# A graph-attention and mixture-of-experts kernel: one gathered tile in 32 is looked up by TensorE instead

## The edit

All projected rows stay in SBUF too (`h_here`, 20 blocks); with the helper buffers they take the place of 32 tiles of the ring, which has 96 tiles now. The tile numbers of the sources are also stored as a table `s_tab`. For 23 of the 664 tiles (three of the first phase, one of every other) nothing is gathered: VectorE compares the tile's sources with the node numbers (one-hot, two halves of 10 blocks), TensorE multiplies the 20 one-hot blocks with the 20 blocks of rows, and ScalarE copies the sum from PSUM into the ring. Buffers of the early and late stages are laid out anew.

```diff
-    RING = 128
+    RING = 96
+    SPACE = 128
     AHEAD = 80
...
+    LOOK = [[NPH_ * PH + n for n in at] for NPH_, at in enumerate(
+        [(29, 30, 31), (31,)] + [(31,)] * (NPH - 3) + [(23,)])]
+    LOOKS = [t for tiles in LOOK for t in tiles]
+    FIRST_LOOKS = len(LOOK[0]) + len(LOOK[1])
...
+    def slot(t):
+        return (t + PH) % RING
...
+        h_here = early(NB * MW).rearrange("p (b w) -> p b w", b=NB)
+        src_oh = early(NB * P).rearrange("p (u b e) -> p u b e", u=2, b=NB // 2)
+        SR = 4
+        src_row = early(SR * P).rearrange("p (u e) -> p u e", u=SR)
...
                 sp.dma_start(h_tab[2 * i * P:(2 * i + 2) * P, :].rearrange("(b p) f -> p b f", p=P),
-                             h_stage[:, i % 2, :, :]).then_inc(h_stored[i % 2], 16)
+                             h_here[:, 2 * i:2 * i + 2, :]).then_inc(h_stored[i % 2], 16)
...
+            def load_sources(q):
+                if q >= SR:
+                    sp.wait_ge(src_oh_made, 2 * (q - SR + 1))
+                sp.dma_start(src_row[:, q % SR, :], s_tab[LOOKS[q], :].partition_broadcast(P))\
+                  .then_inc(src_in[q % SR], 16)
...
             for f in range(2, NPH):
                 load_chain(f)
                 load_X(f)
+                load_sources(FIRST_LOOKS + f - 2)
...
+                if t in LOOKS:
+                    continue
                 pool.indirect_dma_start(
-                    out=ring[:, t % RING, :], out_offset=None, in_=h_tab,
+                    out=ring[:, slot(t), :], out_offset=None, in_=h_tab,
...
+            def look_up(q):
+
+                if q:
+                    pe.wait_ge(looked, q)
+                if q > FIRST_LOOKS:
+                    pe.wait_ge(fac_used, q - FIRST_LOOKS)
+                for u in range(2):
+                    pe.wait_ge(src_oh_made, 2 * q + u + 1)
+                    for b in range(NB // 2):
+                        pe.matmul(found, src_oh[:, u, b, :], h_here[:, u * (NB // 2) + b, :],
+                                  start=(u == 0 and b == 0), stop=(u == 1 and b == NB // 2 - 1))
+                    pe.drain().then_inc(half_used, 1)
+
+            pe.wait_ge(lay_copied, 4)
+            for q in range(FIRST_LOOKS):
+                look_up(q)
...
                 batch(n + 2)
                 if f < NPH - 2:
+                    look_up(FIRST_LOOKS + f)
                     factor(f + 1)
                 batch(n + 3)
...
+            def keep(q):
+                act.wait_ge(half_used, 2 * q + 2)
+                act.activation(ring[:, slot(LOOKS[q]), :], found, ACT.Copy).then_inc(looked, 1)
...
                 exponents(f + 1)
+                keep(FIRST_LOOKS + f)
                 one_hots(n + 4)
...
+            def source_lanes(q):
+                v.wait_ge(src_in[q % SR], 16 * (q // SR + 1))
+                for u in range(2):
+                    if q:
+                        v.wait_ge(half_used, 2 * (q - 1) + u + 1)
+                    v.tensor_tensor(src_oh[:, u, :, :],
+                                    src_row[:, q % SR, :].unsqueeze(1).broadcast_to([P, NB // 2, P]),
+                                    node_id[:, u * (NB // 2):(u + 1) * (NB // 2)].unsqueeze(2)
+                                    .broadcast_to([P, NB // 2, P]), ALU.is_equal).then_inc(src_oh_made, 1)
...
+                v.wait_ge(looked, sum(len(LOOK[g]) for g in range(f + 1)))
...
+
+            for q in range(FIRST_LOOKS):
+                source_lanes(q)
...
                 flush(n)
                 if f < NPH - 2:
+                    source_lanes(FIRST_LOOKS + f)
                     weights(f + 1)
```

More of the change, by code:

```diff
@@ L71, in gat_moe_kernel @@
     PB = PH // BT
+    LOOK = [[NPH_ * PH + n for n in at] for NPH_, at in enumerate(
+        [(29, 30, 31), (31,)] + [(31,)] * (NPH - 3) + [(23,)])]
+    LOOKS = [t for tiles in LOOK for t in tiles]
+    FIRST_LOOKS = len(LOOK[0]) + len(LOOK[1])
+    assert LOOKS[-1] == NT - 1
     assert NT % BT == 0 and CHUNKS * P == E and RING % PH == 0 and H * PH == P
@@ L86, in gat_moe_kernel @@
     ds_tab = nc.dram_tensor("ds_tab", (CHUNKS, 2 * P), i32).ap()
+    s_tab = nc.dram_tensor("s_tab", (TABT, P), fp32).ap()
     rs_tab = nc.dram_tensor("rs_tab", (TABT, P), fp32).ap()
@@ L105, in gat_moe_kernel @@
         bank = [psum[:, i, :] for i in range(8)]
-        ring = sb("ring", [P, RING, MW])
-        ring_flat = ring[:, :, :].rearrange("p s w -> p (s w)")
+        space = sb("space", [P, SPACE, MW])
+        ring = space[:, 0:RING, :]
+        ring_flat = space[:, :, :].rearrange("p s w -> p (s w)")
         used = [0]
@@ L120, in gat_moe_kernel @@
         xT0 = early(4 * F).rearrange("p (u b k n) -> p u b k n", u=2, b=2, k=KF)
-        h_stage = early(4 * MW).rearrange("p (u b f) -> p u b f", u=2, b=2)
         wide = HF + 2 * H
@@ L129, in gat_moe_kernel @@
         ends_f = early(1)
-        drow = early(NB * RL, i32).rearrange("p (u j) -> p u j", u=NB)
         brow = early(RL, i32)
@@ L143, in gat_moe_kernel @@
         st0 = early(NB * 6).rearrange("p (b s) -> p b s", s=6)
-        mean, rstd, sm1, sm2, qn, node_id, node_half = (early(NB) for _ in range(7))
+        mean, rstd, sm1, sm2, qn, node_half = (early(NB) for _ in range(6))
         qi = early(NB, i32)
@@ L156, in gat_moe_kernel @@
         cmp_o = early(TG * NB).rearrange("p (g b) -> p g b", g=TG)
-        assert used[0] <= RING * MW, used
+        assert used[0] <= SPACE * MW - NB * RL, used
+        used[0] = SPACE * MW - NB * RL
+        assert used[0] <= RING * MW
+        drow = early(NB * RL, i32).rearrange("p (u j) -> p u j", u=NB)
+        used[0] = RING * MW
+        h_here = early(NB * MW).rearrange("p (b w) -> p b w", b=NB)
+        src_oh = early(NB * P).rearrange("p (u b e) -> p u b e", u=2, b=NB // 2)
+        SR = 4
+        src_row = early(SR * P).rearrange("p (u e) -> p u e", u=SR)
+        assert used[0] <= SPACE * MW, used
         srcP = sb("srcP", [P, NPH * PH], i32)
@@ L181, in gat_moe_kernel @@
         spos = sb("spos", [P, NB], i32)
+        node_id = sb("node_id", [P, NB])[:, :]
         e_node = sb("e_node", [P, NB, 2 * H])
@@ L235, in gat_moe_kernel @@
         n_blk, n_incl, n_excl = late(NE), late(NE), late(NE)
-        assert (NPH - 1) * PH % RING == 0 and used[0] <= PH * MW
+        assert slot((NPH - 1) * PH) == 0 and slot((NPH - 2) * PH) == 2 * PH and used[0] <= PH * MW
         used[0] = PH * MW
@@ L239, in gat_moe_kernel @@
         x_again = x_again_flat.rearrange("p (b f) -> p b f", b=NB)
-        w1_all = late(NE * KF * HID).rearrange("p (e w) -> p e w", e=NE)
-        FREED = (RING - PH) * MW
+        FREED = 2 * PH * MW
         assert used[0] <= FREED
@@ L244, in gat_moe_kernel @@
         w2_all = late(NE * FC * F).rearrange("p (e c f) -> p e c f", e=NE, c=FC)
+        assert FREED <= used[0]
         raw_off = late(NB * NE).rearrange("p (b e) -> p b e", e=NE)
@@ L261, in gat_moe_kernel @@
         node_ix, dest_ix = late(NH, i32), late(NH, i32)
+        assert used[0] <= RING * MW, used
+        used[0] = RING * MW
+        w1_all = late(NE * KF * HID).rearrange("p (e w) -> p e w", e=NE)
         parts = [0]
@@ L316, in gat_moe_kernel @@
         z_ready, ex_ready = sem("z_ready"), sem("ex_ready")
+        src_oh_made, half_used, looked = (
+            sem(n) for n in ("src_oh_made", "half_used", "looked"))
+        src_in = [sem(f"src_in{u}") for u in range(SR)]
         squared, oh_made = sem("squared"), sem("oh_made")
@@ L319, in gat_moe_kernel @@
         soft = bank[6]
+        found = bank[6][:, 2 * H:2 * H + MW]
         sums = [bank[i] for i in range(6)]
@@ L341, in gat_moe_kernel @@
         y_put = [sem(f"y_put{u}") for u in range(YB)]
-        yA_in = [sem(f"yA_in{n}") for n in range(NB // OUT_SET)]
-        yB_in = [sem(f"yB_in{n}") for n in range(NB // OUT_SET)]
+        y_in = [sem(f"y_in{n}") for n in range(NB // OUT_SET)]
         combined = sem("combined")
@@ L387, in _ @@
                     sp.dma_start(rs_tab.rearrange("(g p) e -> p g e", p=P), RS_rows).then_inc(rs_stored, 16)
+                    sp.dma_start(s_tab.rearrange("(g p) e -> p g e", p=P), s_f).then_inc(rs_stored, 16)
                     sp.wait_ge(row_made, 1)
@@ L394, in _ @@
                                      flags[:, n, :, :]).then_inc(chain_put, 16)
-            sp.wait_ge(rs_stored, 16)
+            sp.wait_ge(rs_stored, 32)
             rs_parts = rs_tab[0:NPH * PH, :].rearrange("(f t) (i r) -> i t f r", t=PH, i=SUB)
@@ L414, in load_X @@
                       .then_inc(X_in[f % 2], 16)
+            def load_sources(q):
[4 more added lines that the diff above has]
+            for q in range(FIRST_LOOKS):
+                load_sources(q)
             sp.wait_ge(chain_put, 48)
@@ L468, in _ @@
                 whole = min(hi, NB - 1)
-                sp.dma_start(yA[:, lo:whole, :], rows_of(ys_tab, 0, lo, whole)).then_inc(yA_in[n], 16)
-            sp.dma_start(yA[0:LASTB, NB - 1, :], ys_tab[full:N, :]).then_inc(yA_in[-1], 16)
```

(38 more changed lines are left out.)

## The computation

```python
# x (2500, 256), src and dst (80000,), dst sorted; H = 4 heads of 64 columns
def gnn(x, src, dst, W, a_src, a_dst):
    h = einsum('nf,hfo->nho', x, W)
    e_s, e_d = einsum('nho,ho->nh', h, a_src), einsum('nho,ho->nh', h, a_dst)
    scores = leaky_relu(e_s[src] + e_d[dst], 0.2)
    m = segment_max(scores, dst, 2500)
    ex = exp(scores - m[dst])
    alpha = ex / maximum(segment_sum(ex, dst, 2500)[dst], 1e-9)
    return relu(segment_sum(alpha[:, :, None] * h[src], dst, 2500)).reshape(2500, 256)
x = x + gnn(layernorm(x), src, dst, ...)
x = x + ffn(layernorm(x), ...)      # 8 experts, top 2, 256 -> 512 -> 256, gelu
```

## Baseline

| what | value |
|---|---|
| time, median of 3 runs (lowest to highest) | 1379.98 us (1376.22 to 1380.4) |
| the profiled execution, its own time | 1378.28 us |
| its span | 1376.5 us |
| busy TensorE matmul / weight load | 706.0 (51%) / 529.2 (38%) us |
| busy VectorE / ScalarE / GpSimd | 748.0 (54%) / 430.7 (31%) / 771.4 (56%) us |
| gathers into the ring (line 530) | 664, 632.1 us busy |
| products on the ring (line 637) | 1328 records, 434.8 us busy |

### Profiler output for the unedited kernel

The page is one execution under the profiler, slowest core; times in us unless marked ns, Lnnn a source line. Parts: engine busy times, 40 slices in busy tenths (PEclk is TensorE's granted clock), DMA queues, the critical chain, the costliest instruction groups (busy, mean ns, idle before and its releaser), DMA issues.

```text
span 1376.5 us, 11297 instructions
## 1 busy us (share of the span) xinstructions
PE 706.0 (51%) x2540; PEld 529.2 (38%) x2540; DVE 748.0 (54%) x1860; ACT 430.7 (31%) x1137; POOL 771.4 (56%) x821
## 2 busy tenths in 40 slices
PE   0620114554543445444454543445446658999990
PEld 0520113343432334333343432333334555776770
DVE  6511224674565546654675555545658785444445
ACT  3440204331442233324341342234324253222220
POOL 6567756666666666666676666666660003444430
PEclk9965556677677776777777777777779657999995
DMA  8353323333333333333333333333338221121117
GB/s 293 127 112 106 107 81 96 90 92 97 97 100 96 96 96 93 96 96 96 93 99 97 96 95 93 98 97 93 97 89 269 83 77 47 63 67 64 65 47 235
DMA packets 78788, 142.20 MB, mean 103 GB/s; under 512 B 22113, under 2 KB 50243, under 8 KB 78595
## 3 DMA queue, kind: packets, MB, share of 16 engines
q0 software_dynamic: 38992, 108.47, 27.9%
q1 hardware_dynamic: 37147, 30.44, 7.2%
q10 hardware_dynamic: 2584, 2.56, 0.6%
HBM read 125.57 MB, written 16.48 MB: 103 GB/s over the span
## 4 chain that ended last, share of the span: by engine, by line
issue 32%; DVE 18%; PE 17%; PEldq 15%; PEld 12%; another core or an unknown queue 2%; DMA 2%; ACT 1%; POOL 1%; DVEq 1%; SPq 0%; POOLq 0%; ACTq 0%
PEldq L639 14%; PEld psum L637 11%; PE psum L727 6%; PE psum L749 6%; DVE acc L1122 3%; PE psum L739 1%; PE psum L588 1%; DVE links L1152 1%; POOL ring L502 1%; DVE C L1162 1%; PE psum L679 1%; PE psum L716 1%; DVE acc L1469 1%; DVE acc L1470 1%
## 5 line engine op out<-in xcount | busy, mean ns | idle before, releaser
L530 POOL DMA_INDIRECT ring<-h_tab,srcP x664 | 632.1, 952 | 310.2 <-issue 190.4
L637 PE MATMUL psum<-ring,shared 128*128 128x260 f32 x1328 | 434.8, 496 | 483.7 <-issue 413.2
L637 PEld LDWEIGHTS psum<-ring,shared 128*128 128x128 f32 x1328 | 326.7, 254 | 581.6 <-issue 461.7
L1122 DVE TENSOR_TENSOR acc<-acc,psum 128x260 f32 x332 | 140.5, 423 | 296.7 <-PEq L639 238.0
L836 ACT ACTIVATE shared<-iota_f,Dcol 128x128 f32<-128x128 f32 x664 | 202.2, 386 | 170.9 <-PEq L639 148.4
L1209 DVE TENSOR_TENSOR ring<-ring,psum 128x2048 f32<-128x2048 f32 x83 | 189.8, 2287 | 37.8 <-remote 32.0
L854 ACT ACTIVATE Ex<-Z 128x128 f32<-128x128 f32 x21 | 6.5, 309 | 455.8 <-issue 306.7
L540 POOL DMA_INDIRECT ring<-z_tab,ring x47 | 45.5, 967 | 136.4 <-DVEq L1422 122.4
L841 ACT ACTIVATE shared<-shared,ones 128x1024 f32<-128x1024 f32 x83 | 95.3, 1148 | 38.5 <-remote 33.5
L938 ACT ACTIVATE RS_all<-psum,tail_consts 128x128 f32<-128x128 f32 x188 | 53.7, 369 | 145.5 <-PE psum L739 132.2
L546 POOL DMA_INDIRECT ys_tab<-shared,ring x47 | 45.9, 976 | 94.1 <-DVE shared L1445 94.1
(11 more groups left out here) (293 smaller groups left out, 678.2 us busy)
## 6 DMA issues: line engine op xcount, KB each, us to landing
ring<-h_tab,srcP POOLq DMA_INDIRECT x664
ring<-in_L_ffn_W SPq DMA_DIRECT2D x16, 512.0 KB, 9.7
h_tab<-ring SPq DMA_DIRECT2D x10, 260.0 KB
ring<-in_x SPq DMA_DIRECT2D x1, 2432.0 KB
z_tab<-ring SPq DMA_DIRECT2D x2, 1024.0 KB, 4.4
ring<-ys_tab SPq DMA_DIRECT2D x4, 512.0 KB, 9.0
ring<-ys_tab ACTq DMA_DIRECT2D x4, 512.0 KB, 9.7
out<-acc SPq DMA_DIRECT2D x4, 512.0 KB
```

Of the source, the lines that this page charges most:

```text
L530: pool.indirect_dma_start(out=ring[:, t % RING, :], out_offset=None, in_=h_tab, in_offset=bass.IndirectOffsetOnAxis(ap=srcP[:, t:t + 1], a ...
L637: pe.matmul(sums[G_at % NSUM][:, 0:MW], dst_oh[:, n % OHB, 2 * g + r, :], ring[:, t % RING, :], start=(r == 0), stop=(r == 1))
L1122: v.tensor_tensor(a, a, sums[(n * GB + g) % NSUM][:, 0:MW], ALU.add).then_inc(flushed, 1)
```

## Timing with the edit

Change in run time: +4.7%.

| | before | changed |
|---|---|---|
| time, median of 10 runs | 1377.93 us (1376.11 to 1380.49) | 1446.3 us (1436.77 to 1494.45) |
| ratio | | 1.047, 95% interval 1.0439 to 1.05 |
| the profiled execution, its own time / span | 1378.28 / 1376.5 us | 1437.15 / 1435.3 us |

The ratio leaves out three disturbed runs of the changed kernel, at 1483 to 1494 us, which the median in the table has in it, and the same is done further down with two of four runs of the kernel without gathers and lookups of 19 tiles, one of four of the kernel with 2 products a lookup, and one of two of the kernel with lookups and no late gathers.

The account below looks back on a forecast made before the run. The prediction took the row gathers, and what they do to the other engines' progress, to set the pace. From 1380 us it took 29 for 23 gathers and added 10 back for the lookups: 1361 us, range 1335 to 1480.

Parts of the forecast that it names:

- The gathers hold the pace: Row-gather stage: gathers, not matmuls, set the pace; 23 fewer at 1.25 us take 29 us off GpSimd's chain.
- The products fit into TensorE's empty time: TensorE, gather stage: 20 products a lookup, 9.4 to 15 us, mostly fit into some 20 us empty per 45 us phase.
- the higher clock: TensorE in the gather stage, clock 0.74: a denser TensorE may also keep the higher clock; no size given.
- The rest of the lookup: VectorE's two compares, 2.9 us a lookup, partly paid, and ScalarE's 0.4 us copy; 10 us of the 29 taken back.
- The smaller ring: Ring of gathered tiles in SBUF: its smaller size costs nothing, as gathers stay 80 tiles ahead.
- The strongest way to the other side: VectorE's in-order chain: lookups cost full work, 19 phases x (9.4 + 2.9) less 29 us, about 1580 us; slower 0.40.

## Afterwards

### Why the prediction was wrong

The prediction said 1361 us, faster, in three steps: the gathers set the pace, so 23 gathers fewer give 29 us; TensorE is empty for some 20 us of each phase, so the 20 products of a lookup mostly fit and the sum has nothing for them; the lookup's other work takes 10 us back. The kernel became slower instead, by 4.7%. The time lies inside the stated range of 1335 to 1480 us, on the side that was given a chance of 0.40.

- **The gathers hold the pace: right for the kernel before.** With 19 tiles neither gathered nor looked up the kernel took 0.9809 of the time before (1387.2 us on that chip), 26.5 us less, 1.4 us a tile; the forecast had 1.25. Whether that comes through GpSimd's own chain or through the drains that gathers make late was not separated. In the changed kernel GpSimd waits longer for finished batches, 183.4 us against 116.6.
- **The products fit into TensorE's empty time: wrong, and this is the main cause.** With 2 products in place of 20 in the same lookups, compares, drains and copy kept, the kernel was 1.3% faster than before (0.9868); with all 20 it is 4.7% slower (1.047). That is 6.0% of 1387 us, 83 us, or 4.4 us for the 18 products of each of 19 lookups, where the sum had nothing. The empty time was real (47.0 of 100 us busy), but it was no free slot: TensorE was waiting there for its own drain to end or for VectorE's sums, and both stand in one ring with the batches: a batch waits until VectorE has added up earlier sums, and VectorE for TensorE's drain. A lookup lies in that ring with its full length (11.4 us from 604.2 to 615.6 us of the changed kernel's trace). With no gather issued after the first 128 tiles, a phase took 41.6 us with lookups and 30.7 us without: 10.9 us, compares and copy included.
- **Where the rest of the 10.9 us went.** In the changed kernel itself a phase grew only by 3.2 us, from 45.3 to 48.5. The granted clock (900 to 1000 us) rose from 0.74 to 0.81 and the batches' records shrank by some 3 us a phase. The tails, which are the time from a batch's last matmul record to the end of its drain, fell from 21.5 to 7.7 us a phase, while the pauses for VectorE's sums rose from 2.6 to 10.9. So a lookup takes the place of waiting that the gathers had caused, but only of about half of its length. The forecast named the higher clock and gave it no number.
- **The rest of the lookup: size right.** 10 us were taken for it. The kernel with 2 products a lookup lies 8.2 us above the one without any lookup (18.3 against 26.5 us below the kernel before; by the two intervals some 4 to 12 us). ScalarE's copy is in both of these kernels and so not in this number. The compares measured 1.49 us each where 1.4 were taken. Leaving them out did not help, though: that kernel took 1485.1 us, slower than the changed one, and the reason stays open.
- **The smaller ring: right.** With all tiles gathered and the ring of 96 the ratio was 1.0001.
- **The strongest way to the other side**, a lookup paid in full in TensorE's order, had the right mechanism. It gave about 1580 us (its terms add up to 1585), outside the prediction's own range, since it left out that the higher clock (some 3 us a phase) and the shorter waits (5.5 us, the share of the gather saved among them) give most of the lookup back.

The sum with the measured terms: 1387 - 26.5 (gathers) + 8.2 (compares, drains, 2 products) + 83 (18 products) = 1452 us, which is 1.047 times 1387 by construction. Measured by itself are the three steps between four kernels; the last step joins two chips by their ratios, as the changed kernel ran where the kernel before took 1377.9 us.

On reading a row of TensorE: the matmul records of a batch may end 10 us ahead of its drain. The Trainium skill, in Perfetto Trace Analysis, section Tensor Engine Instruction (MATMUL, LD_WEIGHTS), says that the end of a TensorE record is estimated from the size of the instruction and is not observed. That bears on the record's end; whether the array works in such a tail is read from the granted clock. In the kernel before, behind a batch whose records end at 506.6 us and whose drain ends at 516.6, these are the windows (PE, PEld, DVE, ACT, POOL busy, PEclk, DMA share, GB/s):

```profile
508.00:512.00 4.00, 0.00 (x0) 0.00 (x0) 0.63 (x2) 0.00 (x0) 3.09 (x4) 0.91 0.42 115
512.00:516.00 4.00, 0.00 (x0) 0.00 (x0) 0.00 (x0) 0.00 (x0) 0.64 (x1) 0.50 0.25 67
```

The clock fell from its level of 2.4 to that of 1.2 GHz, which speaks for an idle array. The pace after GpSimd's last gather agrees with the records: two batches start 4.45 us apart (1051.28 and 1055.73 us), and sixteen records take 3.75 us.

### What to carry to other kernels

An engine that is half idle but sits in the loop that sets the period may have no free time for work that the loop must wait for. Before moving work to it, follow one round of the loop and ask whether the new work lies beside a wait or behind one. Here it stood behind a batch and ahead of the next signal; no kernel tried the lookup at another place of TensorE's order, so whether a cheaper one exists is open. And price a swap in the same loop: here 1.4 us of gather was exchanged for 11.4 us of TensorE's order, and although more than half of that was given back, the rest was about three times the gain (83 us for the 18 products against 26.5 us).

### What the runs showed that I had not expected

- Running gathers make TensorE's drains end late. The same code has drains of 8.8 us in the median with gathers and 3.3 us when the gathers after the first 128 tiles are left out; a phase takes 45.3 us against 30.7. Where GpSimd does not wait for a batch it issues its gathers at an even pace, one per 1.25 us, and the DMA engines are busy 0.35 of the time. What in a gather holds back a drain was not found; no kernel tried another kind of gather.
- The Trainium skill, in SBUF — State Buffer, section Who interferes with whom, holds that only the port pair that VectorE and GpSimd share leads to contention. The trace agrees so far as a gather beside VectorE's compares is longer (1.20 us against 0.95, at 630.55 us). TensorE is not on that pair, and yet its drains in the median end 5 us later with gathers; the measurement decides, and its cause stays open.
- With VectorE's compares (2.9 us a phase) left out and an old one-hot used, the kernel became slower, 1.0692 against 1.047. Its tails grew from 7.7 to 12.9 us a phase. Both kernels have 21 drains that end over 1 us behind the last record in 17 phases; these tails are 9.9 us in the mean without the compares and 5.7 us with them. That it depends on where in the phase the gathers fall is a guess that no run tests.
